# Moving one Silu on ScalarE four steps earlier, and two gate products on VectorE, in a two-layer Mamba network

## The chip, the cores and the metric

The kernel runs on one core of one Trainium2 chip. The metric is the device time of one execution in microseconds (us), here as the median of three runs. TensorE is written PE, VectorE DVE, ScalarE ACT, GpSimd POOL, and SyncE, which issues most transfers, SP.

## What is computed

The input x is 8 batches of 512 rows of 256 values. Four blocks follow one another, each as x = layernorm(x + block(x)): a Mamba block, a mixture of eight experts (one per row), a second Mamba block, and a butterfly network with GELU. The change touches the two Mamba blocks only. Cut to what matters, one of them computes

```python
xin, z = split(x @ in_proj_w.T)                 # 512 + 512 channels
u = silu(causal_conv4(xin) + conv_b)
dt_low, B, C = split(u @ x_proj_w.T)
delta = softplus(dt_low @ dt_proj_w.T + dt_b)
h = exp(delta * A) * h + delta * B * u          # 16 states a channel, over 512 positions
y = sum(h * C, states) + u * D
out = (y * silu(z)) @ out_proj_w.T
```

## The kernel before, in words

Both Mamba blocks are the function `mamba(lay)`, written once for each engine. Each engine has its own hand-written program, and semaphores tie the programs together. A block goes through its 8 batches in turn (b, with g = 8 lay + b), and each batch is STEPS = 32 steps s. The 512 channels are C = 4 chunks of 128; a step is one chunk (c = s // 8), two of the states held by a partition group, and one quarter of the channels of the chunk.

In a step s the work of the recurrence is this:

- ACT (`decays`, L837 to L842) waits until DVE is done with step s - 2, since the decays go to `ring[:, s % 2]`, two buffers deep. It writes a zero (L838) and two exponentials (L840), 128x512 each.
- POOL (`input_terms`, L594) multiplies `dbu`, six buffers deep.
- DVE (`scan`, L1455) runs the recurrence over both states, and multiplies by C (`read_out`, L1465) in three steps of four. In steps with s % 4 = 1, POOL does that product (L606).
- PE (`state_sum`, L1182 and L1186) adds up four steps at a time, at steps 5, 9, 13 and so on.

Around these, each engine does work for the next batch and for the previous one, at steps that are written in the tables `PE_AT`, `ACT_AT`, `DVE_AT` and `POOL_AT`. What concerns the change:

- `take_z` copies the z projection into `yz` at steps 2 and 4. `gate_z` (L814 to L816) applies Silu to all of it (128x2048) in place, at step 16.
- For the next batch, PE convolves (`conv`, L1112, two chunks at steps 13 and 14) what ACT copied at step 13 (`take_x`, L772). ACT takes the results of PE at steps 10, 11, 15 and 16 (`take_conv`, L779), and applies Silu to all of u (`pre_u`, L784, 128x2048) at step 16. These are left out in the last batch of a block.
- PE then forms the rows of B, C and dt (`pre_xdbl`, L1119), and ACT takes them at step 18 (L790).
- `gate` (L1472) multiplies y by Silu(z), a chunk at a time, on DVE. It also frees the PSUM bank of that chunk (`y_free`): chunk 0's before `state_sum` of step 21, chunk 1's before that of step 29.
- In layer 0, from batch 2 on, ACT also copies expert logits at steps 6, 8 and 12 (`gate_out`, L862), and PE's `state_sum` at step 13 waits for the last of them (`lg_sb`). In layer 1, batches 0 to 3, DVE adds the expert outputs and takes statistics at step 15 (L1689, L1514). In the last batch of layer 1, ACT has GELU work at steps 7, 9, 11 and 13 (L935).

An ACTIVATE of another set of functions needs a table load ahead of it (`ACT_TABLE_LOAD`). Exp and Silu are in different sets here; copies need none of their own.

Of the kernel before, what the change touches and what calls it, by code (L numbers as in the profile page):

```python
# [16 lines left out]
def build(nc, hbm, out):  # L17
# [25 lines left out]
    with ctx:  # L43
        def sb(name, shape, dt=FP32):
            return ctx.enter_context(nc.sbuf_tensor(name, shape, dt))
# [22 lines left out]
        stats = sb("stats", [P, TT, 6])  # L68
# [26 lines left out]
        with ExitStack() as own:  # L95
            def sb1(name, shape, dt=FP32):
                return own.enter_context(nc.sbuf_tensor(name, shape, dt))
            yz = sb1("yz", [P, 2, C, L])
            xT = sb1("xT", [P, K, L])
            u = sb1("u", [P, 2, C, L])  # L100
# [153 lines left out]
        def is_last(b):  # L254
# [11 lines left out]
                     out=(21, 21, 23, 23))  # L266
        ACT_AT = dict(z=(2, 2, 4, 4), xT=(6, 6), x=(8, 8, 13, 13), conv=(10, 11, 15, 16), u=16, xdbl=18,
                      dt=(20, 20, 21, 21), exp=22, ln=23, norm=31)
        DVE_AT = dict(gate=(18, 20, 27, 3), res=(23, 25), stats=26, expert=15)
        POOL_AT = dict(delta=(28, 1, 8, 15), norm=31, gather=5, expert=21)  # L270
        ACT_AT["expert"] = 24
        EARLY = 4
        PE_AT["ffn"], ACT_AT["ffn"], DVE_AT["ffn"] = (5, 6, 8, 10, 12, 14, 16), (6, 7, 9, 11, 13), (18, 21)
        PE_AT["gate"], ACT_AT["gate"] = (5, 7, 10), (6, 8, 12)

        NORMS = [("mamba", 0, b) for b in range(B)] + [("expert", 0, b) for b in range(EARLY)]
        for b in range(B):
            NORMS += [("expert", 0, b + EARLY)] if b + EARLY < B else []
            NORMS += [("mamba", 1, b - 1)] if b else []
        NORMS += [("mamba", 1, B - 1)]  # L280

        def norm_no(kind, lay, b):
            return NORMS.index((kind, lay, b))
# [241 lines left out]
        def _(pool):  # L525
# [83 lines left out]
            def mamba(lay):  # L609
                if lay == 0:  # L610
                    make_taps(0)
                for b in range(B):
                    g = b + lay * B
                    for s in range(STEPS):
# [11 lines left out]
                        if b and s == POOL_AT["norm"]:  # L626
                            norm_power(norm_no("mamba", lay, b - 1), True)
                        if lay and b + EARLY < B:
                            if s == POOL_AT["gather"]:
                                gather(b + EARLY)  # L630
                            if s == POOL_AT["expert"]:
                                norm_power(norm_no("expert", 0, b + EARLY), True)
                for t in range(STEPS * (lay + 1) * B - DBU + 1, STEPS * (lay + 1) * B):
# [4 lines left out]
            def experts():  # L638
# [22 lines left out]
                for s in range(2):  # L661
                    pool.wait_ge(y_stored[s], 16 * ((TILES + 1 - s) // 2))
                for e in range(EARLY):
                    gather(e)
# [67 lines left out]
        def _(act):  # L732
# [76 lines left out]
            def take_z(g, c):  # L809
                act.wait_ge(z_ps, C * g + c + 1)  # L810
                ge(act, out_ps, 2 * (g - 1))
                nc.scalar.activation(half(yz, g)[:, c, :], pj[:, c % 2, :], ACT.Copy).then_inc(z_sb, 1)
# [52 lines left out]
            def mamba(lay):  # L865
# [23 lines left out]
                for b in range(B):  # L889
                    g = b + lay * B  # L890
                    for s in range(STEPS):
                        decays(g, s)
                        for c in range(C):
                            if s == ACT_AT["z"][c]:
                                take_z(g, c)
                        if s == ACT_AT["u"]:
                            gate_z(g)
                        if b < B - 1:
                            for k in range(K):
                                if s == ACT_AT["xT"][k]:  # L900
                                    pre_xT(g + 1, k)
                            for c in range(C):
                                if s == ACT_AT["x"][c]:
                                    take_x(g + 1, c)
                            for c in range(C):
                                if s == ACT_AT["conv"][c]:
                                    take_conv(g + 1, c)
                            if s == ACT_AT["u"]:
                                pre_u(g + 1)
                            if s == ACT_AT["xdbl"]:  # L910
                                pre_xdbl(g + 1, R)
                            for c in range(C):
                                if s == ACT_AT["dt"][c]:
                                    take_dt(g + 1, c)
                            if s == ACT_AT["exp"]:
                                delta_exp(g + 1)
                            if s == ACT_AT["ln"]:
                                delta_ln(g + 1)
                        if b and s == ACT_AT["norm"]:
                            normalise(b - 1, norm_no("mamba", lay, b - 1))  # L920
                        if not lay and b >= 2:
                            for k in range(K):
                                if s == ACT_AT["gate"][k]:
                                    gate_columns(b - 2, k, y[:, 1, :])
                            if s == ACT_AT["gate"][K]:
                                gate_out(b - 2, y[:, 1, :])
                        if lay and b == B - 1:
                            if s == ACT_AT["ffn"][0]:
                                for k in range(K):
                                    act.wait_ge(fT_ps, k + 1)  # L930
                                    nc.scalar.activation(xs[:, k, :], pj[:, k, :], ACT.Copy).then_inc(fT_sb, 1)
                            for f in range(FB):
                                if s == ACT_AT["ffn"][1 + f // 2]:
                                    act.wait_ge(fh_ps, f + 1)
                                    nc.scalar.activation(early_hidden(f), pj[:, f % 2, :], ACT.Gelu,  # L935
                                                         bias=gelu_b[:, f:f + 1]).then_inc(fh_sb, 1)
                        if lay and s == ACT_AT["expert"] and b + EARLY < B:
                            normalise(b + EARLY, norm_no("expert", 0, b + EARLY))
# [66 lines left out]
            def last_layer():  # L1005
# [15 lines left out]
                with act.Fori(1, B) as p:  # L1021
                    take_columns(p)
                    hidden(p)

            mamba(0)
            experts()
            mamba(1)
            last_layer()

# [418 lines left out]
        def _(dve):  # L1448
# [79 lines left out]
            def mamba(lay):  # L1528
# [24 lines left out]
                for b in range(B):  # L1553
                    g = b + lay * B
                    for s in range(STEPS):
# [3 lines left out]
                        for c in range(C):  # L1559
                            if s == DVE_AT["gate"][c]:  # L1560
                                if c < C - 1:
# [3 lines left out]
                        if b:  # L1565
                            if s == DVE_AT["stats"]:
                                dve.wait_ge(out_ps, 2 * g)
                                ge(dve, norm_done, norm_no("mamba", lay, b - 1))
                                norm_stats(b - 1, norm_no("mamba", lay, b - 1))
                        if lay and b == B - 1:  # L1570
                            for j in range(2):
                                if s == DVE_AT["ffn"][j]:
                                    add_network(0, j)
                        if lay and s == DVE_AT["expert"] and b + EARLY < B:
                            add_expert(b + EARLY)
# [242 lines left out]
```

## Time and profile before

| | us |
|---|---|
| median of 3 runs | 2539.61 (2536.28 to 2543.37) |
| the profiled execution | 2541.2 |
| its span in the trace | 2539.5 |
| DVE busy | 1870.9 (74%) |
| POOL busy | 1875.3 (74%) |
| PE busy | 1854.3 (73%) |
| ACT busy | 1339.7 (53%) |

Layer 0's recurrence begins at 51.10 us (its first scan) and layer 1's at 1412.36 us; the time between holds the experts. Batches of layer 0 follow one another at some 108.9 us, the early ones of layer 1 at some 116.4 us. A row of the timeline gives the start, the duration, the engine, the line, the operation, what it writes and reads, and, in brackets, how long the engine sat idle before it and who released it. Rows of equal instructions in a run are merged (x2, x4).

### The profile page before, as it was taken

How to read it: one execution, taken by the hardware profiler on the slowest of the kernel's cores; microseconds unless marked ns; L12 is line 12 of the kernel's file. 1: busy time of each engine (PE TensorE's matmuls, PEld its weight loads, DVE VectorE, ACT ScalarE, POOL GpSimd, SP SyncE). 2: the span in 40 equal slices, each digit the busy share in tenths (PEclk: the TensorE clock that was granted, in tenths of full speed). 3: DMA queues.
4: the chain of work that ended last, by engine and by line, in shares of the span. 5: the costliest groups of instructions: out<-in, count | busy, mean ns of one | idle time of the engine just before them, and what ended most of it. 6: DMA issues, size and time to landing. Idle time of an engine off the chain costs nothing. (4 is left out here: it accounts for less than half of the span.)

```text
span 2539.5 us, 27948 instructions
## 1 busy us (share of the span) xinstructions
PE 1854.3 (73%) x8792; PEld 913.5 (36%) x8792; DVE 1870.9 (74%) x1456; ACT 1339.7 (53%) x2479; POOL 1875.3 (74%) x1018
## 2 busy tenths in 40 slices
PE   6756767686686551999996756676867767686998
PEld 2212222232222231888883211222222222243665
DVE  4999999999999963000034999999999999996222
ACT  5756666675766520222233565656667566673232
POOL 3999999999999936890003889999999999992000
PEclk9888978888887665999998878787788879797999
DMA  6663545536454425886543446355363545540000
GB/s 178 171 158 95 129 102 118 130 88 141 109 133 107 94 61 182 286 284 201 186 151 99 117 95 141 85 125 124 85 146 94 127 101 134 125 112 33 34 33 25
DMA packets 193233, 313.38 MB, mean 123 GB/s; under 512 B 32065, under 2 KB 83649, under 8 KB 190802
## 3 DMA queue, kind: packets, MB, share of 16 engines
q1 hardware_dynamic: 186866, 284.56, 43.8%
q0 software_dynamic: 6240, 27.27, 3.0%
q8 instruction: 62, 1.02, 0.2%
q14 instruction: 65, 0.53, 0.1%
HBM read 251.99 MB, written 56.10 MB: 121 GB/s over the span
## 5 line engine op out<-in xcount | busy, mean ns | idle before, releaser
L594 POOL TENSOR_TENSOR dbu<-du_rep,rows_bc 128x1024 f32<-128x1024 f32 x512 | 1193.6, 2358 | 97.2 <-DVE du_rep L1509 45.4
L1455 DVE TENSOR_TENSOR_SCAN ring<-ring,dbu 128x1024 f32<-128x1024 f32 x384 | 876.2, 2282 | 19.7 <-ACT ring L840 19.7
L840 ACT ACTIVATE ring<-delta_rep,a_neg 128x512 f32<-128x512 f32 (+1 forms) x1024 | 658.4, 675 | 0.8
L1465 DVE TENSOR_TENSOR prod<-ring,rows_bc 128x1024 f32<-128x1024 f32 x384 | 470.0, 1224 | 13.2
L1186 PE MATMUL y<-prod,stack 128*32 128x512 f32 x2048 | 325.9, 767 | 105.6 <-POOL prod L606 78.4
L838 ACT ACTIVATE ring<-zero_col 128x1 f32<-128x1 f32 x512 | 87.5, 171 | 571.4 <-DVE prod L1465 523.4
L606 POOL TENSOR_TENSOR prod<-dbu,rows_bc 128x1024 f32<-128x1024 f32 x128 | 301.8, 2358 | 23.5 <-DVE dbu L1455 23.3
L1455 DVE TENSOR_TENSOR_SCAN dbu<-ring,dbu 128x1024 f32<-128x1024 f32 x128 | 291.8, 2280 | 31.8 <-ACT ring L840 31.8
L1182 PE MATMUL y<-u,skip 32*32 32x512 f32 x512 | 107.5, 924 | 233.8 <-DVE prod L1465 202.8
L1662 DVE TENSOR_TENSOR yt<-pj,b 128x512 f32<-128x512 f32 x23 | 15.9, 691 | 329.4 <-PE pj L1350 329.4
L1112 PE MATMUL pj<-xs,taps 32*32 32x509 f32 (+3 forms) x1792 | 200.3, 589 | 13.4 <-ACT xs L772 13.3
L1140 PE MATMUL pj<-xT,w_in 128*128 128x512 f32 x256 | 149.8, 740 | 73.8 <-ACT x L849 55.3
L1186 PEld LDWEIGHTS y<-prod,stack 128*32 128x32 f32 x2048 | 65.5, 131 | 359.9 <-issue 320.7
L672 POOL DMA_INDIRECT yg<-y_sorted,dest x32 | 31.9, 997 | 217.4 <-DMA y_sorted<-yt 208.8
L549 POOL TENSOR_SCALAR ve<-mv 128x4 f32<-128x4 f32 x32 | 7.3, 227 | 240.1 <-DVE mv L1745 171.7
L1350 PE MATMUL pj<-w,hid 128*128 128x256 f32 x736 | 162.7, 379 | 0.0
L1350 PEld LDWEIGHTS pj<-w,hid 128*128 128x128 f32 x736 | 138.2, 190 | 17.8
L1128 PE MATMUL pj<-xd_row,w_dt 16*128 16x512 f32 (+1 forms) x112 | 86.3, 911 | 66.1 <-ACT delta L798 45.3
L962 ACT ACTIVATE hid<-ring,b 128x256 f32<-128x256 f32 x92 | 38.6, 470 | 167.9 <-PE ring L1337 167.9
L1159 PE MATMUL pj<-w_out,yz 128*128 128x256 f32 x512 | 122.4, 383 | 0.0
L1140 PEld LDWEIGHTS pj<-xT,w_in 128*128 128x128 f32 x256 | 58.1, 239 | 173.3 <-issue 139.4
L1101 PE MATMUL pj<-xT,w_in 128*128 128x512 f32 x224 | 103.9, 607 | 19.0 <-ACT xT L736 19.0
(217 smaller groups left out, 2553.4 us busy)
## 6 DMA issues: line engine op xcount, KB each, us to landing
delta_rep<-chunk_scratch SPq DMA_DIRECT2D x248, 256.0 KB, 4.7
du_rep<-chunk_scratch SPq DMA_DIRECT2D x248, 256.0 KB, 7.6
w<-in_W SPq DMA_DIRECT2D x46, 1024.0 KB, 5.7
rows_bc<-xdbl_scratch SPq DMA_DIRECT2D x256, 128.0 KB, 3.0
chunk_scratch<-delta SPq DMA_DIRECT2D x62, 256.0 KB, 2.1
chunk_scratch<-du SPq DMA_DIRECT2D x62, 256.0 KB, 2.3
bf_w<-in_up_w POOLq DMA_DIRECT2D x7, 1024.0 KB, 7.5
bf_w<-in_down_w POOLq DMA_DIRECT2D x7, 1024.0 KB, 8.0
```

What stands on the lines that cost most here:

```text
L594: nc.gpsimd.tensor_tensor(out=dbu[:, t % DBU, :, :], in0=du_rep[:, c % 2, i:i + 1, :].broadcast_to([P, 2, L]), in1=rows_bc[:, 0, 2 * j:2 * ...
L606: nc.gpsimd.tensor_tensor(out=prod[:, t % PRODS, :, :], in0=dbu[:, t % DBU, :, :], in1=rows_bc[:, 1, 2 * j:2 * j + 2, :], op=ALU.mult).the ...
L840: a = nc.scalar.activation(ring[:, s % 2, i, i:L], delta_rep[:, c % 2, q, i:L], ACT.Exp, scale=a_neg[:, c, q, 2 * j + i:2 * j + i + 1])
L1101: i = nc.tensor.matmul(pj[:, c % 2, :], w_in[:, k, c * P:(c + 1) * P], xT[:, k, :], start=(k == 0), stop=(k == K - 1))
L1112: i = nc.tensor.matmul(pj[rows, c % 2, k:L], taps[rows, c, PAD - k, :], xs[rows, c % 2, 0:L - k], start=(k == 0), stop=(k == PAD), tile_po ...
L1140: i = nc.tensor.matmul(pj[:, c % 2, :], w_in[:, k, DI + c * P:DI + (c + 1) * P], xT[:, k, :], start=(k == 0), stop=(k == K - 1))
L1159: m = nc.tensor.matmul(bank, half(yz, g)[:, c, i * P:(i + 1) * P], w_out[:, c, :], start=False, stop=(c == C - 1))
L1182: nc.tensor.matmul(y[rows, c % 2, :], skip[rows, c, :], half(u, g)[rows, c, :], start=True, stop=False, tile_position=(DL * q, DL * q))
L1186: m = nc.tensor.matmul(y[DL * q:DL * (q + 1), c % 2, :], stack[:, :], prod[:, (Q * n + q) % PRODS, i, :], start=False, stop=(j == PAIRS - ...
L1350: m = nc.tensor.matmul(banks[6 + s][:, r * D:(r + 1) * D], hid[:, f, r * P:(r + 1) * P], w2[:, s, f, :], start=(f == 0), stop=(f == FB - 1))
L1455: nc.vector.tensor_tensor_scan(out=term if by_pool(t) else decay, data0=decay, data1=term, initial=0.0, op0=ALU.mult, op1=ALU.add).then_in ...
L1465: nc.vector.tensor_tensor(out=prod[:, s % PRODS, :, :], in0=ring[:, s % 2, :, :], in1=rows_bc[:, 1, 2 * j:2 * j + 2, :], op=ALU.mult).then ...
```

## The change

The step of `gate_z` is taken out of `ACT_AT["u"]` (16), and is now `ACT_AT["zs"]` = 12. The gate products of chunks 0 and 1 go from steps 18 and 20 to steps 16 and 23. Nothing else is changed: every operation has the shape and operands that it had.

```diff
-        DVE_AT = dict(gate=(18, 20, 27, 3), res=(23, 25), stats=26, expert=15)
+        DVE_AT = dict(gate=(16, 23, 27, 3), res=(23, 25), stats=26, expert=15)
...
+        ACT_AT["zs"] = 12
...
-                        if s == ACT_AT["u"]:
+                        if s == ACT_AT["zs"]:
                             gate_z(g)
```

On ACT, at steps 16 and 17 of batch 1 of layer 0, these instructions stand before the change (`yz<-yz` and `u<-u` are the two Silus, `ring<-delta_rep,a_neg` are the exponentials of a step):

```order
205 L838 ACTIVATE ring<-zero_col 128x1
206 L840 ACTIVATE ring<-delta_rep,a_neg 128x512
207 L840 ACTIVATE ring<-delta_rep,a_neg 128x511
208 L816 ACT_TABLE_LOAD
209 L816 ACTIVATE yz<-yz 128x2048
210 L779 ACTIVATE u<-pj,chan 128x512
211 L784 ACTIVATE u<-u 128x2048
212 L838 ACTIVATE ring<-zero_col 128x1
213 L840 ACT_TABLE_LOAD
214 L840 ACTIVATE ring<-delta_rep,a_neg 128x512
215 L840 ACTIVATE ring<-delta_rep,a_neg 128x511
```

With the change, steps 12 and 13 of the same batch read so (lines are one higher in the changed file):

```order
194 L841 ACTIVATE ring<-delta_rep,a_neg 128x512
195 L841 ACTIVATE ring<-delta_rep,a_neg 128x511
196 L817 ACT_TABLE_LOAD
197 L817 ACTIVATE yz<-yz 128x2048
198 L839 ACTIVATE ring<-zero_col 128x1
199 L841 ACT_TABLE_LOAD
200 L841 ACTIVATE ring<-delta_rep,a_neg 128x512
201 L841 ACTIVATE ring<-delta_rep,a_neg 128x511
202 L773 ACTIVATE xs<-pj 128x512 x2
```

And steps 16 and 17 read so:

```order
210 L839 ACTIVATE ring<-zero_col 128x1
211 L841 ACTIVATE ring<-delta_rep,a_neg 128x512
212 L841 ACTIVATE ring<-delta_rep,a_neg 128x511
213 L780 ACTIVATE u<-pj,chan 128x512
214 L785 ACT_TABLE_LOAD
215 L785 ACTIVATE u<-u 128x2048
216 L839 ACTIVATE ring<-zero_col 128x1
217 L841 ACT_TABLE_LOAD
218 L841 ACTIVATE ring<-delta_rep,a_neg 128x512
219 L841 ACTIVATE ring<-delta_rep,a_neg 128x511
```

The Silu of z has moved ahead by four steps, with a table load ahead of it and another ahead of the exponentials of step 13; at step 16 the Silu of u keeps its own pair. So each of the 14 batches that have both Silus has four table loads in this part where it had two, 28 more in all, and the load for u now stands behind the copy L780, not ahead of it.

On DVE, steps 16 to 21 of batch 1 of layer 0 read so before (`yz<-y,yz` is a gate product; the scans are the rows with output `ring` or `dbu`, named SCALAR_TENSOR_TENSOR here and TENSOR_TENSOR_SCAN in the trace):

```order
106 L1455 SCALAR_TENSOR_TENSOR ring<-ring,dbu 128x1024
107 L1465 TENSOR_TENSOR prod<-ring,rows_bc 128x1024
108 L1455 SCALAR_TENSOR_TENSOR dbu<-ring,dbu 128x1024
109 L1455 SCALAR_TENSOR_TENSOR ring<-ring,dbu 128x1024
110 L1465 TENSOR_TENSOR prod<-ring,rows_bc 128x1024
111 L1472 TENSOR_TENSOR yz<-y,yz 128x512
112 L1455 SCALAR_TENSOR_TENSOR ring<-ring,dbu 128x1024
113 L1465 TENSOR_TENSOR prod<-ring,rows_bc 128x1024
114 L1455 SCALAR_TENSOR_TENSOR ring<-ring,dbu 128x1024
115 L1465 TENSOR_TENSOR prod<-ring,rows_bc 128x1024
116 L1472 TENSOR_TENSOR yz<-y,yz 128x512
117 L1455 SCALAR_TENSOR_TENSOR dbu<-ring,dbu 128x1024
```

With the change, steps 16 to 18 read so:

```order
106 L1456 SCALAR_TENSOR_TENSOR ring<-ring,dbu 128x1024
107 L1466 TENSOR_TENSOR prod<-ring,rows_bc 128x1024
108 L1473 TENSOR_TENSOR yz<-y,yz 128x512
109 L1456 SCALAR_TENSOR_TENSOR dbu<-ring,dbu 128x1024
110 L1456 SCALAR_TENSOR_TENSOR ring<-ring,dbu 128x1024
111 L1466 TENSOR_TENSOR prod<-ring,rows_bc 128x1024
```

The gate product of chunk 0 now stands between the product of step 16 and the scan of step 17, where it stood ahead of the scan of step 19. That of chunk 1 has gone from before the scan of step 21 to before the scan of step 24. The orders of PE, POOL and SP are unchanged.

## Rows read from the trace of the kernel before

**Rows 1.** The page, part 1: busy time and share of each engine.

```profile
PE 1854.3 (73%) x8792; PEld 913.5 (36%) x8792; DVE 1870.9 (74%) x1456; ACT 1339.7 (53%) x2479; POOL 1875.3 (74%) x1018
```

**Rows 2.** The waits of DVE: engine, line, releaser, us in total, times, longest.

```profile
DVE dbu L1455 <- ACT ring L840: 31.8, 13, 3.7
...
DVE ring L1455 <- ACT ring L840: 19.7, 19, 1.4
```

**Rows 3.** Timeline of ACT, layer 0, batch 2, steps 16 to 19 (start, duration in us).

```profile
314.44 1.28 ACT L840 ACTIVATE ring<-delta_rep,a_neg 128x512 f32<-128x512 f32 x2
315.74 1.28 ACT L816 ACT_TABLE_LOAD   x1
...
318.85 0.67 ACT L779 ACTIVATE u<-pj,chan 128x512 f32<-128x512 f32 x1
319.55 1.91 ACT L784 ACTIVATE u<-u 128x2048 f32<-128x2048 f32 x1
...
321.53 1.28 ACT L840 ACT_TABLE_LOAD   x1
322.83 1.30 ACT L840 ACTIVATE ring<-delta_rep,a_neg 128x512 f32<-128x512 f32 x2
...
326.74 1.28 ACT L840 ACTIVATE ring<-delta_rep,a_neg 128x512 f32<-128x512 f32 x2
```

**Rows 4.** Timeline of DVE, the same batch: scans 13 and 17, gate product.

```profile
308.51 2.28 DVE L1455 TENSOR_TENSOR_SCAN dbu<-ring,dbu 128x1024 f32<-128x1024 f32 x1
...
324.16 2.29 DVE L1455 TENSOR_TENSOR_SCAN dbu<-ring,dbu 128x1024 f32<-128x1024 f32 x1 [3.00 <-ACT ring L840]
...
329.81 0.68 DVE L1472 TENSOR_TENSOR yz<-y,yz 128x512 f32<-128x512 f32 x1
```

**Rows 5.** Timeline of ACT, layer 0, batch 2, steps 12 and 13.

```profile
301.87 1.28 ACT L840 ACTIVATE ring<-delta_rep,a_neg 128x512 f32<-128x512 f32 x2
303.09 0.18 ACT L862 ACTIVATE zero_row<-y 128x32 f32<-128x32 f32 x1
...
306.56 1.06 ACT L772 ACTIVATE xs<-pj 128x512 f32<-128x512 f32 x2
```

**Rows 6.** Timeline of PE, layer 0, batch 2, steps 13 and 14.

```profile
306.62 1.92 PE L1186 MATMUL y<-prod,stack 128*32 128x512 f32 x16
308.48 7.05 PE L1112 MATMUL pj<-xs,taps 32*32 32x512 f32 x64
```

**Rows 7.** Timeline of DVE, layer 0, batch 7: scan 17.

```profile
866.70 2.29 DVE L1455 TENSOR_TENSOR_SCAN dbu<-ring,dbu 128x1024 f32<-128x1024 f32 x1 [0.48 <-ACT ring L840]
```

**Rows 8.** Timeline of PE, then of DVE, layer 0, batch 4: before scan 19.

```profile
538.49 3.64 PE L1186 MATMUL y<-prod,stack 128*32 128x512 f32 x16 [4.30 <-POOL prod L606]
...
548.58 2.30 DVE L1455 TENSOR_TENSOR_SCAN ring<-ring,dbu 128x1024 f32<-128x1024 f32 x1 [0.36 <-ACT ring L840]
```

**Rows 9.** Timeline of ACT, then of DVE, layer 1, batch 2, steps 11 to 15.

```profile
1680.29 0.69 ACT L779 ACTIVATE u<-pj,chan 128x512 f32<-128x512 f32 x1 [3.29 <-PE pj L1112]
...
1680.97 1.29 ACT L840 ACTIVATE ring<-delta_rep,a_neg 128x512 f32<-128x512 f32 x2
...
1685.81 2.28 DVE L1455 TENSOR_TENSOR_SCAN dbu<-ring,dbu 128x1024 f32<-128x1024 f32 x1
...
1694.91 8.71 DVE L1689 SCALAR_TENSOR_TENSOR x<-yg,w_top,x 128x256 f32<-128x256 f32 x4
```

**Rows 10.** Timeline of ACT, then of DVE, layer 1, batch 7, steps 12 to 17.

```profile
2243.07 1.30 ACT L840 ACTIVATE ring<-delta_rep,a_neg 128x512 f32<-128x512 f32 x2
...
2251.62 2.30 DVE L1455 TENSOR_TENSOR_SCAN ring<-ring,dbu 128x1024 f32<-128x1024 f32 x1 [1.10 <-ACT ring L840]
...
2262.58 2.29 DVE L1455 TENSOR_TENSOR_SCAN dbu<-ring,dbu 128x1024 f32<-128x1024 f32 x1 [0.48 <-ACT ring L840]
```

**Rows 11.** Windows of two batches: length; busy PE, PEld, DVE, ACT, POOL.

```profile
375.60:484.46 108.86, 78.33 (x409) 29.60 (x408) 104.00 (x69) 72.19 (x134) 104.02 (x53) 0.84 0.50 117
1644.04:1760.44 116.40, 80.58 (x385) 27.18 (x384) 114.29 (x82) 73.22 (x135) 110.70 (x61) 0.79 0.48 114
```

## The prediction

> **What bounds the kernel now.** I read the page first. DVE and POOL are each busy for nearly three quarters of the span, and ACT for half of it [rows 1]. By windows, a batch of layer 0 lasts 108.86 us with 104.00 us of DVE and 104.02 us of POOL in it, and an early batch of layer 1 lasts 116.40 us with 114.29 and 110.70 us [rows 11]. So DVE sets the pace of the recurrence, POOL is close behind it, and the question is for whom DVE waits. Its list of waits has two rows on ACT's exponentials: 31.8 us in 13 waits ahead of scans of the kind s % 4 = 1, and 19.7 us in 19 waits ahead of the others [rows 2]. The timeline shows what the 13 are. Ten stand ahead of scan 17 in batches that run both Silus at step 16: 3.00 us in nine, 3.7 in one. These are all of layer 0 but its last, and batches 4 to 6 of layer 1. Two of 0.48 us stand ahead of scan 17 in the last batch of either layer, where the Silu of z is alone [rows 7, 10], and one is 0.2 us. In batches 0 to 3 of layer 1, DVE's 11 us of expert work at step 15 (four additions take 8.71 us [rows 9]) hide ACT's group wholly. Ahead of scan 24 stands a wait of 1.0 to 1.3 us for the work of steps 21 to 23; most of the 19 are this.
>
> **What a group costs.** From the load at 321.53 to the exponentials at 322.83 is 1.30 us, and those take another 1.30. From the start of a Silu (319.55) to the load that follows it is 1.98 us [rows 3]. A Silu alone therefore puts 1.30 + 1.98 + 1.30 + 1.30 = 5.88 us between the end of one step's exponentials and the next step's. DVE needs 3.46 us from one such scan to the next and trails ACT by 1.90, so a lone Silu delays it by some 0.5 us: the 0.48 us of the last batches confirms it [rows 7].
>
> In these rows an instruction starts 1.30 us after the load ahead of it, and the load itself 0.02 us after what precedes it (314.44 + 1.28, then 315.74) [rows 3]. The Trainium skill (ScalarE: Activation LUTs, What ACT_TABLE_LOAD costs) puts a switch at 1.28 us for the load and 1.38 us more for a drain, which would make the lone group 2.8 us longer and every batch slower. The rows leave no room for that drain, and the sum goes by them.
>
> **Scan 13, batches with nothing else late.** In batch 2 of layer 0 the exponentials of step 12 end at 301.87 + 1.28 = 303.15 [rows 5]. With the Silu behind them those of step 13 are ready at 303.15 + 5.88 = 309.03, and 0.1 us later for the copy of the logits (0.18 us, overlapped) that comes from batch 2 on. Scan 13 starts at 308.51 now [rows 4]. It is delayed by 0.65 us, and by 0.55 in batches without that copy.
>
> **Scan 17.** The load for u now stands behind `take_conv` of chunk 3, so the time of PE's convolutions counts. They take 7.05 us from 308.48, when the sum ahead of them ends (306.62 + 1.92) [rows 6]. Two things move them. The sum waits for the logits, which now come at 306.4 instead of 303.1; and the copies that feed them start at 309.1 instead of 306.56 [rows 5]. Their first result is there at some 309.7, so the convolutions run from 309.75 to 316.8. Then come 0.07 us, 0.70 us for the copy (318.85 to 319.55 [rows 3]) and 5.88 us: the exponentials of step 17 are ready at 323.45. DVE would be ready at 321.16 (324.16 less 3.00 [rows 4]) + 0.65 + 0.60, the last being the gate product of chunk 0, which now stands here. That makes 322.4, so DVE still waits 1.1 us, and scan 17 starts at 323.5. Against 324.16 that is 0.68 us, and the gate product (0.60 us net, at 329.81 now [rows 4]) is already done: 1.28 us saved by scan 19. Without the copy of the logits it is 1.4.
>
> **Scan 19.** POOL's product of step 13, PE's sum over steps 12 to 15, the rows of B and C, their copy by ACT and the exponentials of step 19 form a chain that does not move with DVE. In batch 2 it ends at 326.74 + 1.28 = 328.02 [rows 3] and scan 19 starts at 330.4, so a start 1.3 us sooner is free; batches 0, 3, 5, 6 and layer 1's 4 and 6 have 1.5 us or more. In batch 4 DVE waits for this chain already, by 0.36 us, since PE's sum waited 4.30 us for POOL [rows 8]; batch 1 has 0.1 us in hand. These two save nothing. Layer 1's batch 5 has its convolutions late, which they stay: 1.0 saved. In all: layer 0 batches 2, 3, 5, 6 at 1.3, batch 0 and layer 1's 4 at 1.4, its 6 at 1.3 and its 5 at 1.0, which is 10.3 us.
>
> **The gate product of chunk 1** costs nothing and brings nothing. It moves from ahead of scan 21 to ahead of scan 24, and both places lie between the product of step 19, from which ACT's run of copies, Exp and Ln up to scan 24 starts, and that wait. DVE reaches scan 24 at the same time as now. What could be lost is 0.60 us a batch in 14 batches if step 29's sum, which needs the bank, came to wait; it is six steps off.
>
> **Layer 1, batches 0 to 3.** Here there is no wait to shorten, and a new one comes. ACT waited 3.29 us for PE's convolution of chunk 1, so the exponentials of step 12 end only at 1680.97 + 1.29 = 1682.26, 0.1 us ahead of scan 12. With 5.88 us behind them those of step 13 are ready at 1688.14, against 1685.81 for scan 13 now [rows 9]: 2.35 us, and some 0.15 more at step 14, since two copies follow. The expert work that hides the group now comes two steps too late for this. All four batches have that lateness (0.0 to 0.1 us in hand at step 12). It recurs undiminished, because POOL's next batch starts from ACT's Ln at step 23, which moves with DVE. 4 x 2.5 = 10.0 us lost. From below the bound is 0.55 each (2.2 us in all), were ACT to come to step 12 as early as in layer 0.
>
> **The last batches.** Layer 0's exchanges 0.55 for 0.65. In layer 1's, GELU groups at steps 11 and 13 leave ACT no slack: step 12's exponentials end at 2244.37, step 13's then at 2250.25 instead of 2246.35, and scan 14, which waits for ACT already, moves from 2251.62 by 3.9 us. The 0.48 at scan 17 goes (0.56 in start) [rows 10]. Net 3.3.
>
> **Sum.** -10.3 + 10.0 + 0.1 + 3.3 = +3.1 us on the profiled execution's 2541.2, so 2544.3. That execution is 1.6 us above the median of the runs, 2539.6, and I give 2543 on that scale. 0.3% (7.6 us) is about what a measurement of this kernel can tell from no change, so I forecast no measurable change: the time saved where both Silus met is spent again where the group was hidden or ACT was already late. POOL is no new bound: DVE would need 107.5 us for a layer 0 batch, and POOL is busy for 104.0 [rows 11].
>
> **Rivals.**
> - *Slower: POOL's chain takes the gain.* If the chain before scan 19 binds in every batch as in batches 1 and 4, all ten gains are lost: +13.4, so 2553. For it: two batches of seven are there now, and POOL's lead depends on transfers that vary from batch to batch. Against: the other eight end their chain early enough. It decides from a chain 1 us later than in batch 2. Chance 0.18.
> - *Faster: layer 1 hides the group after all.* If POOL, PE and ACT come early enough to step 12, because a delayed DVE gives POOL lead, only 2.2 of the 10.0 us is lost: 2535; with scan 17 also coming 0.5 to 1 us sooner, since PE's convolutions are ready, down to 2528. For it: POOL has two waits of 0.5 to 0.7 us on DVE and ACT in such a batch. Against: its start is tied to ACT's Ln. Chance 0.13, about half of it beyond 0.3%.
> - *Neither counts*: the forecast, 2538 to 2548, chance 0.61. The other 0.08 is unnamed, half on each side.
>
> **How the numbers follow.** The range goes to the slower rival and to the middle of the faster one: 2530 to 2555, leaving out less than 0.2. Beyond 0.3% slower (over 2547.2) lie the slower rival, the unnamed half and a little of the forecast, 0.22; faster 0.10; within 0.68.
>
> **What would show it.** In layer 0: scan 13 with a wait of 0.5 to 0.6, scan 17 with about 1.1 where it had 3.00, the wait ahead of scan 24 unchanged at 1.0 to 1.3, and waits of over 1 us ahead of scan 19 in batches 1 and 4. In layer 1, batches 0 to 3: a wait of 2.2 to 2.4 us ahead of scan 13 and batches some 2.5 us longer. Last batch: scan 14 waiting some 3 us. ACT has 28 table loads more, 36 us busy. I am wrong if scan 13 of layer 1 has a wait under 1 us, or if DVE comes to wait for POOL's `dbu`.

## The result

The changed kernel takes 2549.02 us, the median of 11 runs (2544.96 to 2552.94), against 2539.61 for the kernel before (11 runs beside it, 2536.28 to 2544.62). The ratio is 1.0032, with a 95% interval of 1.0023 to 1.0041. It is slower by some 8 us, by its middle just past the 0.3% that the prediction took as the limit of telling. The prediction had 2543 us and no measurable change. 2549 lies inside its range of 2530 to 2555, but outside the 2538 to 2548 of its forecast; to a loss of more than 0.3% it gave a chance of 0.22. The profiled execution took 2550.18 us, with a span of 2548.4 against 2539.5.

The page of the kernel after, part 1 (to be read beside [rows 1]):

```profile
PE 1854.4 (73%) x8792; PEld 916.1 (36%) x8792; DVE 1874.2 (74%) x1456; ACT 1376.5 (54%) x2507; POOL 1875.2 (74%) x1018
```

ACT has 28 instructions and 36.8 us more, 1.31 us for each new table load. The others do what they did. The waits of DVE after (engine, line, releaser, us in total, times, longest), against [rows 2]:

```profile
DVE ring L1456 <- ACT ring L841: 29.0, 18, 4.5
DVE dbu L1456 <- ACT ring L841: 28.6, 27, 2.3
```

The sum grows by 6.1 us, from 51.5 to 57.6, and it is spread over more places. Layer 0, batch 3 shows where. The timeline of DVE after (start, duration, and in brackets the wait ahead) has scan 13, the gate product of chunk 0, scan 17, the product of step 18 and scan 24:

```profile
415.02 2.29 DVE L1456 TENSOR_TENSOR_SCAN dbu<-ring,dbu 128x1024 f32<-128x1024 f32 x1 [0.57 <-ACT ring L841]
...
427.70 0.68 DVE L1473 TENSOR_TENSOR yz<-y,yz 128x512 f32<-128x512 f32 x1
429.36 2.29 DVE L1456 TENSOR_TENSOR_SCAN dbu<-ring,dbu 128x1024 f32<-128x1024 f32 x1 [0.97 <-ACT ring L841]
...
433.87 1.22 DVE L1466 TENSOR_TENSOR prod<-ring,rows_bc 128x1024 f32<-128x1024 f32 x1
...
453.33 2.30 DVE L1456 TENSOR_TENSOR_SCAN ring<-ring,dbu 128x1024 f32<-128x1024 f32 x1 [1.38 <-ACT ring L841]
```

One wait of 3.00 us has become waits of 0.57 and 0.97 and 0.60 us of gate product; but the wait ahead of scan 24 has grown from 1.0 to 1.38. Layer 1, batch 2, ACT and then DVE:

```profile
1680.46 0.69 ACT L780 ACTIVATE u<-pj,chan 128x512 f32<-128x512 f32 x1 [3.45 <-PE pj L1113]
...
1682.45 1.28 ACT L817 ACT_TABLE_LOAD   x1
1683.74 1.91 ACT L817 ACTIVATE yz<-yz 128x2048 f32<-128x2048 f32 x1
...
1688.35 2.29 DVE L1456 TENSOR_TENSOR_SCAN dbu<-ring,dbu 128x1024 f32<-128x1024 f32 x1 [2.33 <-ACT ring L841]
...
1697.57 8.56 DVE L1690 SCALAR_TENSOR_TENSOR x<-yg,w_top,x 128x256 f32<-128x256 f32 x4
```

ACT is as late to step 12 as it was [rows 9], and the Silu that stands behind it now costs DVE 2.33 us; the expert additions that used to hide it come 9 us later. The last batch, DVE:

```profile
2237.02 2.30 DVE L1456 TENSOR_TENSOR_SCAN ring<-ring,dbu 128x1024 f32<-128x1024 f32 x1 [4.46 <-ACT ring L841]
...
2256.03 2.29 DVE L1456 TENSOR_TENSOR_SCAN dbu<-ring,dbu 128x1024 f32<-128x1024 f32 x1 [1.96 <-ACT ring L841]
2261.27 2.30 DVE L1456 TENSOR_TENSOR_SCAN ring<-ring,dbu 128x1024 f32<-128x1024 f32 x1 [2.95 <-ACT ring L841]
```

Windows of a batch of layer 0 and of one of layer 1 after (length; busy PE, PEld, DVE, ACT, POOL; granted clock, DMA share, GB/s), against [rows 11]:

```profile
372.60:480.80 108.20, 80.48 (x409) 29.79 (x408) 104.30 (x69) 74.82 (x136) 105.44 (x53) 0.83 0.50 118
1644.05:1763.37 119.32, 79.07 (x385) 27.35 (x384) 114.54 (x81) 75.68 (x137) 111.31 (x61) 0.80 0.47 111
```

Measured from the first scan of a batch to the first of the next, the difference between the two profiled executions adds up so:

| stretch | predicted, us | measured, us |
|---|---|---|
| up to the first scan | 0 | -1.0 |
| layer 0, batches 0 to 6 | -6.6 | -5.4 |
| layer 0, batch 7, and the experts | +0.1 | -0.9 |
| layer 1, batches 0 to 3 | +10.0 | +12.7 |
| layer 1, batches 4 to 6 | -3.7 | -2.8 |
| layer 1, batch 7, up to its last scan | +3.3 | +6.4 |
| sum | +3.1 | +9.0 |

### The profile page after: what moved, and what is told of

It is laid out like the page before. It is cut to its first block and busy times, and to the rows that moved or that the text cites. A ratio compares the mean times of both kernels' runs of the same rounds, so it can differ in the third digit from the quotient of the medians.

```text
span 2548.4 us, 27976 instructions
## 1 busy us (share of the span) xinstructions
PE 1854.4 (73%) x8792; PEld 916.1 (36%) x8792; DVE 1874.2 (74%) x1456; ACT 1376.5 (54%) x2507; POOL 1875.2 (74%) x1018
## 5 line engine op out<-in xcount | busy, mean ns | idle before, releaser
L1141 PE MATMUL pj<-xT,w_in 128*128 128x512 f32 x256 | 149.1, 736 | 77.3 <-ACT x L850 56.6
L1102 PE MATMUL pj<-xT,w_in 128*128 128x512 f32 x224 | 110.9, 641 | 20.6 <-ACT xT L737 20.6
```

The source lines that it names most:

```text
L1102: i = nc.tensor.matmul(pj[:, c % 2, :], w_in[:, k, c * P:(c + 1) * P], xT[:, k, :], start=(k == 0), stop=(k == K - 1))
L1141: i = nc.tensor.matmul(pj[:, c % 2, :], w_in[:, k, DI + c * P:DI + (c + 1) * P], xT[:, k, :], start=(k == 0), stop=(k == K - 1))
```

## The experiments

Each diff is against the changed kernel, and each ratio is to the kernel before on the same chip. Two explanations stood open for what the prediction missed: that the gate products' new places cost time by themselves (where the texts on record say G, this is meant), or that the executions vary in what the change does not touch. The loss at scan 13 in layer 1's early batches was to be shown as a cause too, and not only as a wait.

**The gate products put back.**

```diff
-        DVE_AT = dict(gate=(16, 23, 27, 3), res=(23, 25), stats=26, expert=15)
+        DVE_AT = dict(gate=(18, 20, 27, 3), res=(23, 25), stats=26, expert=15)
```

> The changed kernel with both gate products back at steps 18 and 20; the Silu of z stays at step 12. Theory G: the gate product of chunk 0 at step 16 stands ahead of DVE's product of step 18, from which ACT's unbroken run of work up to scan 24 starts. So it costs 0.6 us in layer 1's batches 0 to 3, where scan 17 has no wait to hide it, and nothing elsewhere. G expects those batches 0.6 us shorter than in the changed kernel (batch 2: 118.7 instead of 119.3 us), layer 0's batches unchanged at 108.2, and 2.4 us less in all: about 2546.6 on the scale on which the changed kernel has 2549.0. Rival S: the gate products are free, and scan 24's wait of 1.38 us instead of 1.0 comes from the Silu alone. S expects layer 1's batches as they are in the changed kernel and 2549.

Measured: 2547.79 us (2545.42 to 2550.96), ratio 1.0023 (1.0013 to 1.0033), 0.0009 or 2.3 us under the changed kernel's ratio, for 2.4 expected; the intervals overlap, so the ratios alone do not decide. DVE in layer 0, batch 3: scan 17 and the product of step 18, then scan 24.

```profile
429.39 2.29 DVE L1456 TENSOR_TENSOR_SCAN dbu<-ring,dbu 128x1024 f32<-128x1024 f32 x1 [1.57 <-ACT ring L841]
...
433.91 1.23 DVE L1466 TENSOR_TENSOR prod<-ring,rows_bc 128x1024 f32<-128x1024 f32 x1
435.05 0.68 DVE L1473 TENSOR_TENSOR yz<-y,yz 128x512 f32<-128x512 f32 x1
...
453.54 2.30 DVE L1456 TENSOR_TENSOR_SCAN ring<-ring,dbu 128x1024 f32<-128x1024 f32 x1 [1.18 <-ACT ring L841]
```

The wait ahead of scan 17 takes back the 0.60 (1.57 for 0.97). Where nothing else is late, a batch of layer 0 lasts as long as with the change (108.21 us in batches 2 and 4), so the gate products' places are worth nothing there. Batches 1 and 6 had waits of 0.54 and 0.46 us ahead of scan 19 (batch 6 below) and lasted 109.06 us; the kernel before had its only such wait in batch 4 [rows 8], and the changed kernel had none. In batches 0 to 3 of layer 1, scan 24 starts 27.40 us after scan 16, where it was 28.00 with the change in all four. In this one execution the four batches together are no shorter for it, 477.5 us against 477.1: waits ahead of scans 9 and 12 took 0.9 us more, and the expert additions 1.8 us more.

**The gate products alone.**

```diff
-        ACT_AT["zs"] = 12
+        ACT_AT["zs"] = 16
```

> The kernel before with only the two gate products moved to steps 16 and 23; both Silus stay at step 16. Theory G: scan 17's wait in layer 0 falls from 3.0 to 2.4 us, since the product of chunk 0 fills it, but scan 24's wait grows by as much, and batches stay at 108.86 us; layer 1's batches 0 to 3 grow by 0.6 us each (batch 2 from 116.4 to 117.0). In all +2.4 us, 2542. What the prediction held: 0.6 us saved in each of ten batches and nothing lost, 2533.6. Rival S: no change, 2539.6.

Measured: 2546.83 us (2543.01 to 2548.2), ratio 1.0020 (1.0011 to 1.0029). That is 5 us slower than before by its middle, 2.8 by its lower end, where 2.4 was expected, with a Silu that has not moved: the places of the gate products do cost time. Scan 17 waits 2.40 for 3.00 and scan 24 waits 1.38 in the ten batches, which last 108.88 us as before. So the cost is in layer 1. There each of batches 0 to 3 lost the expected 0.60 from scan 16 to scan 24. In the profiled execution the four are 6.9 us longer than before, though: 2.4 us is this, some 3 us are waits ahead of scans 7 to 12, and 1.3 us are the additions. Both vary from execution to execution also where no gate product moved (last section), and no run shows whether a part of them belongs to this edit.

**Chunk 0's gate product alone at step 16, and chunk 1's alone at step 23.** Both with the Silu at 16.

```diff
-        DVE_AT = dict(gate=(16, 23, 27, 3), res=(23, 25), stats=26, expert=15)
+        DVE_AT = dict(gate=(16, 20, 27, 3), res=(23, 25), stats=26, expert=15)
-        ACT_AT["zs"] = 12
+        ACT_AT["zs"] = 16
```

> The kernel before with only the gate product of chunk 0 moved, from step 18 to step 16. Theory G: it is this product alone that delays DVE's product of step 18 by 0.6 us in layer 1's batches 0 to 3, and so scan 24. Scan 17's wait in layer 0 falls from 3.0 to 2.4 us with batches unchanged at 108.9; layer 1's time from scan 16 to scan 24 in batch 2 is 28.0 us as in b_gates_only, against 27.4 with the product at step 18. In all like b_gates_only. Rival: the product of chunk 1 costs it, and this kernel runs as the one before.

> The kernel before with only the gate product of chunk 1 moved, from step 20 to step 23. Theory G: no change of any batch (scan 24's wait stays at 1.0 us, scan 16 to scan 24 takes 27.4 us in layer 1's batch 2), the time that of the kernel before within 0.1%. Rival: it costs 0.6 us in each of layer 1's batches 0 to 3, and 2.4 in all.

(For the second, the tuple is `gate=(18, 23, 27, 3)`.) Measured: chunk 0 alone 2543.73 us (2541.25 to 2546.7), ratio 1.0011 (1.0001 to 1.0020); chunk 1 alone 2540.25 us (2535.18 to 2543.44), ratio 0.9992 (0.9983 to 1.0001). In layer 1, from scan 16 to 24, the first has 28.00 us in all four early batches, the second 27.40 (27.58 in batch 2). DVE of the first, layer 1, batch 2, scans 16 and 24:

```profile
1705.71 2.27 DVE L1456 TENSOR_TENSOR_SCAN ring<-ring,dbu 128x1024 f32<-128x1024 f32 x1
...
1709.15 0.68 DVE L1473 TENSOR_TENSOR yz<-y,yz 128x512 f32<-128x512 f32 x1
...
1733.71 2.30 DVE L1456 TENSOR_TENSOR_SCAN ring<-ring,dbu 128x1024 f32<-128x1024 f32 x1 [1.60 <-ACT ring L841]
```

Chunk 1 is free, as predicted; chunk 0 costs. Why shows between the product of step 18 and scan 24, in layer 0, batch 3. Here the kernel before: these two on DVE, then ACT at steps 20 and 21, then PE's products for chunks 2 and 3 of dt.

```profile
437.53 1.22 DVE L1465 TENSOR_TENSOR prod<-ring,rows_bc 128x1024 f32<-128x1024 f32 x1
...
456.99 2.30 DVE L1455 TENSOR_TENSOR_SCAN ring<-ring,dbu 128x1024 f32<-128x1024 f32 x1 [1.01 <-ACT ring L840]
...
438.85 0.17 ACT L838 ACTIVATE ring<-zero_col 128x1 f32<-128x1 f32 x1 [1.52 <-DVE prod L1465]
...
442.91 0.17 ACT L838 ACTIVATE ring<-zero_col 128x1 f32<-128x1 f32 x1 [0.33 <-DVE prod L1465]
...
445.42 0.69 ACT L797 ACTIVATE du<-pj,chan 128x512 f32<-128x512 f32 x1
...
441.57 3.75 PE L1128 MATMUL pj<-xd_row,w_dt 16*128 16x512 f32 x4 [3.49 <-ACT delta L798]
```

And the changed kernel, the same steps, ACT and then PE (its DVE rows are shown with the result):

```profile
435.19 0.17 ACT L839 ACTIVATE ring<-zero_col 128x1 f32<-128x1 f32 x1 [0.28 <-DVE prod L1466]
...
438.80 0.18 ACT L839 ACTIVATE ring<-zero_col 128x1 f32<-128x1 f32 x1
...
441.75 0.69 ACT L798 ACTIVATE du<-pj,chan 128x512 f32<-128x512 f32 x1 [0.31 <-PE pj L1129]
...
437.91 3.75 PE L1129 MATMUL pj<-xd_row,w_dt 16*128 16x512 f32 x4 [2.25 <-ACT delta L799]
```

Before, ACT waited 0.33 us at step 21 for the product of step 19. With the gate product gone from ahead of that product this wait is gone, but ACT waits 0.31 us instead for PE, ahead of the copy of chunk 3 at step 21 (441.75). PE's products start from ACT's copies of step 20, and these from DVE's product of **step 18**. They end 6.57 us after it in both kernels (438.75 to 445.32, and 435.09 to 441.66). So the path to scan 24 leads from the product of step 18 over ACT to PE and back to ACT, and in the kernel before the wait for the product of step 19 only lay beside PE's time. From the end of the product of step 18 to scan 24 it takes 18.24 us with the change (433.87 + 1.22 to 453.33), and 18.24 before (437.53 + 1.22 = 438.75 to 456.99). It is 18.2 us in all 14 such batches with the change, and in 11 of the 14 before. From the end of the product of step 19 (438.55 and 442.81) it is 14.78 us with the change and 14.18 before, so that product does not set the pace. A gate product behind step 18 is inside this stretch and costs nothing. One ahead of it costs its 0.60 us, unless DVE waits at scan 17 anyway: then the wait pays, and neither place gains anything. That is layer 0 and batches 4 to 6 of layer 1, and the reason why only batches 0 to 3 of layer 1 lose.

**The Silu at step 12 only where it pays.** The early batches of layer 1 and the last batch keep it at 16.

```diff
-        DVE_AT = dict(gate=(16, 23, 27, 3), res=(23, 25), stats=26, expert=15)
+        DVE_AT = dict(gate=(18, 20, 27, 3), res=(23, 25), stats=26, expert=15)
-                        if s == ACT_AT["zs"]:
+                        if s == (16 if lay and (b < EARLY or b == B - 1) else ACT_AT["zs"]):
```

> The Silu of z at step 12 in layer 0 and in batches 4 to 6 of layer 1; at step 16 in batches 0 to 3 and 7 of layer 1, where the expert work or nothing else stands. Gate products at 18 and 20. If the loss sits where the prediction puts it, layer 1's batches 0 to 3 have no wait ahead of scan 13 and take 116.4 us again, the last batch's scan 14 waits 1.1 us, and the gain of 0.65 us a batch in the ten others stays: 2539.6 - 6.5 = 2533. If the new waits at scan 9 (1.7 us, layer 1's batch 0) and scan 8 (4.5 us, its last batch) of the changed kernel come from the earlier start of those batches and not from the Silu's place in them, they stay here, and the sum is 2538.

Measured: 2536.78 us (2533.01 to 2540.67), ratio 0.9986 (0.9977 to 0.9996). It beats both kernels. Windows of layer 1, batch 2 and batch 5:

```profile
1641.64:1758.08 116.44, 81.56 (x385) 27.58 (x384) 114.44 (x81) 73.22 (x135) 110.91 (x61) 0.79 0.49 114
1982.73:2090.86 108.13, 79.78 (x385) 27.48 (x384) 104.22 (x70) 73.84 (x133) 104.18 (x53) 0.82 0.50 118
```

The early batches are back at 114.23, 117.72, 116.44 and 116.35 us. Of the ten that were to gain, eight do: batch 0 of layer 0 lasts 105.80 us, and seven last 108.1 to 108.4. Batches 1 and 6 of layer 0 waited 0.99 and 0.59 us ahead of scan 19, lasted 109.50 and 109.19 us, and gained nothing. The gain of some 0.65 us a batch is real where the chain to scan 19 is not late, and so is the place of the loss. The two new waits of the changed kernel at scans 9 and 8 did not stay (0.21 and 0.76 us here); with that, 2533 us was expected, 3.8 less than came. From the experiment with the gate products back to this one the ratio falls by 0.0037, or 9.4 us: four waits of 2.2 to 2.3 us at scan 13 are 9.2, and the last batch's waits at scans 13, 14 and 17 are 4.9 us there and 1.8 here, 12.3 in all by the rows. Each ratio is uncertain by 0.0010, or 2.5 us.

**The Silu at step 14.**

```diff
-        DVE_AT = dict(gate=(16, 23, 27, 3), res=(23, 25), stats=26, expert=15)
+        DVE_AT = dict(gate=(18, 20, 27, 3), res=(23, 25), stats=26, expert=15)
-        ACT_AT["zs"] = 12
+        ACT_AT["zs"] = 14
```

> The Silu of z at step 14 in every batch, gate products at 18 and 20. At step 14 no copy that PE's convolutions need stands behind it, so they should end as in the kernel before, and the exponentials of step 17 should be ready 0.5 us sooner than with step 12. In layer 1's batches 0 to 3 ACT is on time at step 14, so scan 15 should wait 0.5 us where scan 13 waited 2.3. In the last batch scan 15 should wait 0.5 us. Theory that lateness of ACT sets the price: layer 0's batches 107.7 us, layer 1's batch 2 117.0 us, in all 2532 to 2534. Rival, that the price is the two more table loads wherever they stand: no better than a_gates_back, 2546.

Measured: 2555.86 us (2550.72 to 2558.9), ratio 1.0060 (1.0047 to 1.0074), the slowest of all. The expectation failed. ACT, then DVE, layer 0, batch 3, around steps 14 and 15:

```profile
418.15 0.17 ACT L839 ACTIVATE ring<-zero_col 128x1 f32<-128x1 f32 x1 [1.07 <-DVE prod L1466]
418.26 1.28 ACT L841 ACTIVATE ring<-delta_rep,a_neg 128x512 f32<-128x512 f32 x2
...
420.17 2.27 DVE L1456 TENSOR_TENSOR_SCAN ring<-ring,dbu 128x1024 f32<-128x1024 f32 x1
...
425.46 2.30 DVE L1456 TENSOR_TENSOR_SCAN ring<-ring,dbu 128x1024 f32<-128x1024 f32 x1 [1.76 <-ACT ring L841]
```

DVE goes from scan 13 to scan 14 in 2.20 us, since POOL does the product of step 13, so ACT, which starts a step's exponentials when DVE is done two steps back, has them ready at 418.26 + 1.28 = 419.54, only 0.63 us ahead of scan 14. For a lone Silu at step s the rows give one rule: wait = 5.88 - (time from scan s to scan s + 1) - (lead of step s's exponentials). At step 14 that is 5.88 - 3.46 - 0.63 = 1.79, and 1.76 was measured in 14 of the 16 batches; at step 12 of layer 0 it is 5.88 - 3.46 - 1.90 = 0.52; in the early batches of layer 1, where the lead is 0.1, it is 2.3. In layer 0 scan 17 then waits 1.36 us, so the two waits together are 3.12 for the 3.00 of the kernel before, and a batch gains nothing (109.1 us). The profiled execution is the fastest of this version's five, 5 us under their median, so it does not hold all of the loss.

**The Silu at step 11.**

```diff
-        DVE_AT = dict(gate=(16, 23, 27, 3), res=(23, 25), stats=26, expert=15)
+        DVE_AT = dict(gate=(18, 20, 27, 3), res=(23, 25), stats=26, expert=15)
-        ACT_AT["zs"] = 12
+        ACT_AT["zs"] = 11
```

> The Silu of z at step 11 in every batch, gate products at 18 and 20. A lone group costs 5.88 us between two steps' exponentials, less 3.46 us for DVE's step, less the lead with which the exponentials of the step ahead of it were ready; step 11's lead is 1.9 us everywhere. At step 11 the copy of convolution chunk 1 stands behind the Silu. Layer 0: scan 12 waits 5.88 + 0.6 - 3.46 - 1.9 = 1.1 us, where scan 13 waited 0.5. Layer 1, batches 0 to 3: ACT stood idle for 3.3 us for PE's convolution at this place, the Silu fits into that, and only the load ahead of the exponentials is new: scan 12 waits 1.2 to 1.3 us and scan 13 not at all, where scan 13 waited 2.3. Batches of some 108.7 us in layer 0 and some 117.6 in layer 1's batch 2. Rival, that layer 1 pays 2.3 us for a lone group wherever it stands ahead of the expert work: 118.7.

Measured: 2545.2 us (2542.4 to 2547.3), ratio 1.0016 (1.0007 to 1.0025). Scan 12 waits 1.07 us in batches 0 to 6 of layer 0, as expected, and scan 17 then 1.08 where it waited 1.57, so that a batch lasts 108.1 us where it had 108.2, and not the 108.7 expected. In layer 1, scan 12 waits 1.27, 2.20, 2.34 and 1.18 us, where 1.2 to 1.3 was expected in all four. ACT, then DVE, layer 1, batch 2:

```profile
1676.12 1.91 ACT L817 ACTIVATE yz<-yz 128x2048 f32<-128x2048 f32 x1
1679.19 0.69 ACT L780 ACTIVATE u<-pj,chan 128x512 f32<-128x512 f32 x1 [1.16 <-PE pj L1113]
...
1682.58 2.30 DVE L1456 TENSOR_TENSOR_SCAN ring<-ring,dbu 128x1024 f32<-128x1024 f32 x1 [2.34 <-ACT ring L841]
```

The Silu fills a gap in which ACT waited for PE's convolution, but that convolution ends only 1.16 us after the Silu does, and the exponentials stand behind both.

**The Silu of u in two parts**, on top of the version that pays: chunks 0 to 2 ahead of the copy of chunk 3, chunk 3 behind it.

```diff
-            def pre_u(g):
-                act.wait_ge(conv_sb, C * (g + 1))
-                nc.scalar.activation(half(u, g), half(u, g), ACT.Silu).then_inc(u_ready, 1)
+            def pre_u(g, first):
+                act.wait_ge(conv_sb, C * (g + 1) - (1 if first else 0))
+                part = half(u, g)[:, 0:C - 1, :] if first else half(u, g)[:, C - 1, :]
...
+                            if s == ACT_AT["u"]:
+                                pre_u(g + 1, True)
...
-                                pre_u(g + 1)
+                                pre_u(g + 1, False)
```

> c_z12_where_it_pays, and the Silu of u cut in two: chunks 0 to 2 ahead of the copy of chunk 3's convolution at step 16, chunk 3 behind it. The table load and most of the Silu then lie in the time in which ACT waits for PE and copies. From the end of step 16's exponentials to those of step 17: 1.30 for the load, 1.5 for 128x1536, 0.70 for the copy, 0.75 for 128x512, 1.30 and 1.30, or 6.85 us instead of 7.15. Theory that ACT's group sets scan 17: its wait falls from 1.57 to 1.3 us and layer 0's batches from 108.2 to 107.9, 3 us in all, 2533.5 where c_z12_where_it_pays has 2536.8. Rival, that PE's chain to scan 19 or ACT's run to scan 24 takes it back: 108.2.

Measured: 2532.43 us (2531.07 to 2538.49), ratio 0.9970 (0.9960 to 0.9981), the fastest version here, 8.5 us under the kernel before by the medians. ACT, layer 0, batch 3, steps 16 and 17, then DVE's scan 17:

```profile
420.62 1.28 ACT L786 ACT_TABLE_LOAD   x1
421.92 1.48 ACT L786 ACTIVATE u<-u 128x1536 f32<-128x1536 f32 x1
423.31 0.67 ACT L780 ACTIVATE u<-pj,chan 128x512 f32<-128x512 f32 x1
424.01 0.63 ACT L786 ACTIVATE u<-u 128x512 f32<-128x512 f32 x1
...
427.33 2.29 DVE L1461 TENSOR_TENSOR_SCAN dbu<-ring,dbu 128x1024 f32<-128x1024 f32 x1 [1.29 <-ACT ring L844]
```

Scan 17 waits 1.29 for 1.57, and most batches of layer 0 last 107.9 us, as expected, where they lasted 108.2. The gain is small because PE is done with chunk 3 early in the load, at 420.95 us. In the version that pays, ACT waited 0.41 us for PE ahead of this copy; the load now fills that time, and the second instruction of the Silu takes back some 0.1 us of it.

## Why the prediction was right in part and wrong in part

**What a group costs: right.** 5.88 us held wherever it could be checked, and a new load costs 1.31 us of ACT (36.8 us over 28). By the Trainium skill (ScalarE: Activation LUTs, What ACT_TABLE_LOAD costs), 28 switches with their drains would be some 74 us, an estimate from the page's 2.66 us for a switch. The rows after bear out the smaller price: the load at 1682.45 is followed by the Silu at 1683.74, 1.29 us later.

**Scan 13 and scan 17 in layer 0: right.** Waits of 0.57 (0.55 to 0.65 forecast, with one of 0.82 in batch 1) and of 0.97 (forecast 1.1).

**Layer 1, batches 0 to 3, scan 13: right**, 2.31, 2.33, 2.33 and 1.95 us for 2.2 to 2.4. The faster rival (the group hidden after all) did not happen. The experiment with these batches at step 16 shows this to be the main loss: it is also what decides the sign.

**The gate product of chunk 0: wrong.** This is the step that failed. The prediction counted 0.60 us of it as saved in each of ten batches, and said that ACT's run up to scan 24 starts from the product of step 19 and that the wait there stays at 1.0 to 1.3. It does not: the path leads from the product of step 18 over PE's dt products, which end 6.57 us after it in either kernel, and scan 24 follows 18.24 us after it. So scan 24 gains what the product of step 18 gains, 0.65 us, and not 1.3; the wait ahead of it grows to 1.38; and in batches 0 to 3 of layer 1 the gate product lands on the path, 4 x 0.60 = 2.4 us. The 0.33 us for which ACT waited on the product of step 19 stood in the trace before and looked like the start of the path. PE's products beside it, which end 0.1 us before ACT's copy of chunk 3 starts, stood there too. The chunk 0 experiment shows that the place of this product costs 0.60 us in these batches, the rows above show by which path, and the chunk 1 experiment shows that the other half of this step, chunk 1 free, holds.

**Batches 1 and 4 of layer 0: wrong here, and only in part by its reasoning.** "These two save nothing" took one execution's late chain for a property of the batch. They saved 0.66 and 1.42 us. Among others, waits ahead of scan 19 come in batch 4 before, in 1 and 6 with the gate products back, in 5 of layer 1 and 6 of layer 1 with chunk 0's alone, and in none with the change. Batch 1 of layer 0 is late more often than others: it waits there in three of the five experiments with an earlier Silu of z (0.54, 0.99 and 0.92 us), and then saves nothing, as predicted. What varies is when POOL's product reaches PE, and how fast PE is. In batch 6 of the version with the gate products back, ahead of such a wait, PE's sum over steps 12 to 15 and the rows of B and C read:

```profile
751.08 3.64 PE L1187 MATMUL y<-prod,stack 128*32 128x512 f32 x16 [3.15 <-POOL prod L607]
754.66 4.79 PE L1120 MATMUL pj<-u,w_x 128*48 128x512 f32 x8
```

In batch 2 of the same execution, without the wait, PE waited 1.95 us for POOL and the same two stretches take 1.92 and 3.63 us. The mean granted clock from 750 to 760 us was 0.66, and 1.00 in the like 10 us of batch 2 (316.6 to 326.6): TensorE was at its lower level (1.2 GHz) for a part of the time in the one, and at the upper (2.4 GHz) throughout in the other. The slower rival rested on this chain binding everywhere, and it did not; that the result (2549 us) lies nearer to its 2553 than to the forecast's 2543 has other causes.

**The last batch: right in its step, and more came.** Scans 13 and 14 wait 1.96 and 2.95 us; less the 1.10 that was there [rows 10] this is 3.8 for the 3.9 forecast, and the 0.48 at scan 17 has gone. But scan 8 waited 4.46 us, where it waited 1.39 before, and nothing that stands ahead of it in this batch was changed. ACT's waits for PE at steps 6 and 7 account for it, before the copies of PE's transposes and the GELUs. First before:

```profile
2226.18 0.69 ACT L935 ACTIVATE w_in<-pj,gelu_b 128x512 f32<-128x512 f32 x1 [0.33 <-PE pj L1208]
2227.90 0.69 ACT L935 ACTIVATE w_in<-pj,gelu_b 128x512 f32<-128x512 f32 x1 [1.03 <-PE pj L1208]
```

and after:

```profile
2225.93 1.09 ACT L932 ACTIVATE xs<-pj 128x512 f32<-128x512 f32 x2 [0.99 <-PE pj L1200]
...
2231.42 0.69 ACT L936 ACTIVATE w_in<-pj,gelu_b 128x512 f32<-128x512 f32 x1 [1.82 <-PE pj L1209]
2233.64 0.69 ACT L936 ACTIVATE w_in<-pj,gelu_b 128x512 f32<-128x512 f32 x1 [1.53 <-PE pj L1209]
```

That is 1.36 us before and 4.34 after, 3.0 of the 3.1 us. PE's products for these GELUs took 8.80 us for 7.11, with a mean granted clock of 0.73 against 0.91 over the 18 us around them, and in both executions they had first waited for the transfer of their weights. In the eight experiments the wait at scan 8 was 0.76 to 3.83 us, in no order that goes with their edits, so I take its 3.1 us as chance in one execution. That last step is argued, not shown: no run isolates it.

**The sum.** 6.0 us were missed in the profiled execution. In the ten batches that gain, 8.2 us were saved for 10.3. Two misses cancel in part here, by luck: the eight that were counted at 10.3 us saved 6.1, and batches 1 and 4, counted at nothing, saved 2.1. Of the 8.2, 6.6 is the corrected 0.65 a batch, and 1.6 came from two of them in which the kernel before had waits of its own in this execution (0.36 at scan 19 in batch 4 of layer 0, 3.7 for 3.0 at scan 17 in batch 5 of layer 1). In layer 1's early batches 12.7 us were lost for 10.0: 8.9 at scan 13, 2.4 by the gate product, and 1.4 in waits and additions that vary. The last batch has the 3.1 of scan 8. And 2.0 went the other way, 1.0 ahead of the first scan and 1.0 between batch 7 of layer 0 and layer 1, where the change touches next to nothing; that was not forecast either. By the ratios over all runs the change costs 8 us, and 6 with the gate products put back, which by its middle is inside the limit of telling.

## What to carry to other kernels

Ask of a moved filler what it stood behind: it is free inside a stretch that a chain over other engines covers, and costs its full time ahead of the start of that chain. A small wait in front of an instruction (here 0.33 us) does not show that what it waits for is this start, since another engine's work can run beside it and end at the same time. Find the start by the distance that stays the same: here 18.24 us from the product of step 18 in both kernels, but 14.18 and 14.78 from that of step 19. And a table of steps need not be the same for every batch: the move was good in ten batches and bad in five, and the version that makes the distinction is faster than both.

## What the hardware showed

The expert additions of DVE end with POOL's instructions. Timelines of the version with the gate products alone, layer 1, batch 2: the last two of DVE's four additions,

```profile
1698.66 2.59 DVE L1690 SCALAR_TENSOR_TENSOR x<-yg,w_top,x 128x256 f32<-128x256 f32 x1
1701.17 2.56 DVE L1690 SCALAR_TENSOR_TENSOR x<-yg,w_top,x 128x256 f32<-128x256 f32 x1
```

and POOL's instructions beside them:

```profile
1698.59 2.37 POOL L595 TENSOR_TENSOR dbu<-du_rep,rows_bc 128x1024 f32<-128x1024 f32 x1
1700.92 2.53 POOL L595 TENSOR_TENSOR dbu<-du_rep,rows_bc 128x1024 f32<-128x1024 f32 x1
```

The four of POOL end at 1695.95, 1698.45, 1700.96 and 1703.45; the additions end at 1696.23, 1698.74, 1701.25 and 1703.73, each 0.28 or 0.29 us later. Of the 160 additions of these batches in all ten traces, 158 end 0.28 or 0.29 us behind a POOL instruction. So an addition of 256 elements takes one POOL instruction of 1024, about 2.5 us, and the four take 8.71 us before [rows 9], 8.56 with the change and 9.89 here, by where in a POOL instruction the first one falls. With no POOL product beside them, ahead of layer 1's recurrence, four of the same additions take 1.67 us. DVE's scans and products, which read `ring` from PSUM and so have one input in SBUF, take 2.26 to 2.30 and 1.22 or 1.23 us in the kernel before, though POOL is busy beside them for over 90% of that time. All three fit the shared port of the Trainium skill (SBUF — State Buffer, SBUF: two separate sides): of a DVE instruction with two SBUF inputs and a GpSimd instruction that reads SBUF, the one that starts first has it for its whole length, and the other waits. Over the ten traces the four additions of an early batch take 7.94 to 10.14 us, which no count of work in the diff foretells.
